# Who rounds the first inputs: one engine in turn, with the first values and the weight splits moved

**Profiler page.** One profiled execution on the slowest core, in us unless ns is written; L12 is line 12 of the kernel. 1 busy time (PEld: TensorE's weight loads), 2 busy tenths in 40 slices (PEclk: granted clock), 3 DMA queues, 4 the chain that ended last, 5 costly groups with the idle time before them and its releaser, 6 DMA issues. The chain is left out here.

```text
span 452.4 us, 6948 instructions; the slowest of 8 cores (446.0 to 452.4 us)
## 1 busy us (share of the span) xinstructions
PE 386.6 (85%) x2604; PEld 351.1 (78%) x2604; DVE 296.7 (66%) x602; ACT 252.8 (56%) x451; POOL 232.9 (51%) x229
## 2 busy tenths in 40 slices
PE   2998999997695786969989989799999999987482
PEld 2997888986684785959979979789989889976341
DVE  2276768697657766556867777577777767564444
ACT  3427173624317264565767777577878876665132
POOL 1436758264713369365745827726828733661230
PEclk9999999998889697688999999999999999999776
DMA  7722343010006202002303204101041211001000
GB/s 219 246 95 72 141 164 140 2 48 0 1 3 233 93 0 94 0 2 97 136 2 127 106 0 157 78 1 49 15 172 48 72 46 49 0 1 46 1 0 12
DMA packets 7376, 31.34 MB, mean 69 GB/s; under 512 B 2096, under 2 KB 2224, under 8 KB 5040
## 3 DMA queue, kind: packets, MB, share of 16 engines
q1 hardware_dynamic: 7344, 30.91, 19.1%
HBM read 30.77 MB, written 0.13 MB: 68 GB/s over the span
## 5 line engine op out<-in xcount | busy, mean ns | idle before, releaser
L135 PE MATMUL b_slot<-wb_hi,ctx_features_hi 128*128 128x256 f32 (+1 forms) x208 | 61.0, 293 | 1.0 <-PEq L152 1.0
L136 PE MATMUL b_slot<-wb_lo,ctx_features_hi 128*128 128x256 f32 (+1 forms) x208 | 58.8, 282 | 0.0
L137 PE MATMUL b_slot<-wb_hi,ctx_features_lo 128*128 128x256 f32 (+1 forms) x208 | 58.3, 280 | 0.0
L1460 PE MATMUL b_slot<-pT,vx 128*128 128x256 f32 (+1 forms) x208 | 50.8, 383 | 1.3 <-ACT rsum_rows L1060 1.1
L721 POOL TENSOR_TENSOR wb_lo<-wb_raw,wb_hi 128x1536 fp32r<-128x1536 f32 (+1 forms) x16 | 38.6, 2416 | 15.7 <-ACT wb_hi L715 15.7
L1460 PEld LDWEIGHTS b_slot<-pT,vx 128*128 128x128 f32 (+1 forms) x208 | 37.8, 191 | 6.3 <-issue 1.5
L1197 DVE TENSOR_REDUCE mxp<-b_slot 128x1 f32<-128x1024 f32 (+1 forms) x32 | 30.9, 986 | 15.5 <-PE b_slot L137 15.5
L1017 ACT ACTIVATE probs_cross<-b_slot,mxx 128x1024 f32<-128x1024 f32 (+1 forms) x32 | 29.4, 927 | 19.2 <-DVE mxx L1201 19.2
L135 PEld LDWEIGHTS b_slot<-wb_hi,ctx_features_hi 128*128 128x128 f32 (+1 forms) x208 | 38.6, 185 | 1.4 <-issue 1.2
L136 PEld LDWEIGHTS b_slot<-wb_lo,ctx_features_hi 128*128 128x128 f32 (+1 forms) x208 | 38.4, 185 | 0.5
L137 PEld LDWEIGHTS b_slot<-wb_hi,ctx_features_lo 128*128 128x128 f32 (+1 forms) x208 | 38.6, 186 | 0.0
(11 more groups left out here) (313 smaller groups left out, 1247.6 us busy)
## 6 DMA issues: line engine op xcount, KB each, us to landing
wb_raw<-dram_w_group SPq DMA_DIRECT2D x8, 1024.0 KB, 7.3
vg_raw<-dram_abc_vg SPq DMA_DIRECT2D x4, 1024.0 KB, 6.1
wp_raw<-dram_w_proj SPq DMA_DIRECT2D x8, 512.0 KB, 3.3
sqk_raw<-dram_abc_sqk SPq DMA_DIRECT2D x3, 768.0 KB, 5.4
wo_raw<-dram_abc_wo SPq DMA_DIRECT2D x4, 512.0 KB, 3.8
ff_raw<-dram_w_gate SPq DMA_DIRECT2D x2, 1024.0 KB, 6.3
ff_raw<-dram_w_up SPq DMA_DIRECT2D x2, 1024.0 KB, 5.3
ff_raw<-dram_w_down SPq DMA_DIRECT2D x2, 1024.0 KB, 5.3
```

The lines of the kernel that those rows point to most:

```text
L135: pe.matmul(out, lh, rh, start=first, stop=False, **kw)
L136: pe.matmul(out, lh, rl, start=False, stop=False, **kw)
L137: return pe.matmul(out, ll, rh, start=False, stop=last, **kw)
L1460: last = pe.matmul(at("OX", g)[:, 0, 0:2 * P], vx[g % 2][0:r, t], pT[m % 2][0:r, i], start=t == 0, stop=t == CT - 1)
```

**Starting point.**

- time, median of 3 runs: 454.99 us
- the profiled execution's own time: 454.44 us
- its span on the slowest core: 452.4 us
- PE, DVE, ACT, POOL busy: 386.6, 296.7, 252.8, 232.9 us
- PE busy and granted clock, 143.5 to 152.8 us: 4.66 of 9.30 us, 0.57
- the same, 152.8 to 170 us: 14.85 of 17.20 us, 0.93
- the same, 170 to 185 us: 11.42 of 15.00 us, 0.69
- the same, 185 to 200 us: 11.53 of 15.00 us, 0.84
- the same, 200 to 230 us: 29.03 of 30.00 us, 0.90

**Task.**

```python
def _div_clamp_fp8(x, scale):
    y = jnp.clip(x.astype(jnp.float32) / scale, -FP8_MAX, FP8_MAX)
    y = y.astype(jnp.bfloat16).astype(jnp.float32)
    return _fp8_roundtrip(y)

def _fp8_linear_pertensor(x, wq, w_scale, in_scale):
    xq = _div_clamp_fp8(x, in_scale)
    return jnp.einsum('bsi,oi->bso', xq * in_scale, wq) * w_scale

ln_out = _ln(hidden_states, ln_w, ln_b)
q = _ln(_fp8_linear_pertensor(ln_out, wq, wq_scale, q_in_scale).reshape(b, s, g, hpg, d), qln_w, qln_b)
k = _ln(_fp8_linear_pertensor(ln_out, wk, wk_scale, k_in_scale).reshape(b, s, g, d), kln_w, kln_b)
v = _fp8_linear_pertensor(ln_out, wv, wv_scale, v_in_scale).reshape(b, s, g, d)
core = _gqa(q, k, v).reshape(b, s, nh * d)
qx = _ln(_fp8_linear_pertensor(ln_out, wqx, wqx_scale, qx_in_scale).reshape(b, s, g, hpg, d), qxln_w, qxln_b)
kx, vx = jnp.split(jnp.einsum('bsi,oi->bso', cond, w_kv_x), 2, axis=-1)
kx = _ln(kx.reshape(b, sc, g, d), kxln_w, kxln_b)
xout = _gqa(qx, kx, vx.reshape(b, sc, g, d)).reshape(b, s, nh * d)
```

**Patch.** VectorE now does the whole rounding of own inputs, keys' inputs and values' inputs, in this order, the values' after the second half of the context keys is normed. The first group's values get a PSUM slot of their own ("V") and are projected after the first queries are turned. VectorE takes statistics and norms of the first queries and keys straight from PSUM, without ScalarE's copy and GpSimd's two operations. The load of group 1, its scaling and its centring come earlier, ScalarE's and GpSimd's splits of groups 1 and 2 stand at other places of their lists, and the first own scores go ahead of the first context scores.

```diff
@@ SyncE, stage one and two
+                elif i == KD:
+                    load_group(sp, wb, dram, 1)
...
-            load_group(sp, wb, dram, 1)
@@ PSUM slots
-        small("X", 0, 3), small("X", 1, 3)
+        small("X", 0, 3), small("V", 0), small("X", 1, 3)
@@ GpSimd
+            scale_group(pool, wb, 1)
             x_roots(0, 0)
-            round_fp8_finish(pool, y_all[:, 1], e_all[:, 1], wide_all[:, 1], xq_all[:, 1], s["rounded_v"], 0)
             low_group(pool, wb, 1, "ctx")
+            qk_roots(0)
             x_roots(0, 1)
-            qk_roots(0)
-            qk_normed(0)
-            scale_group(pool, wb, 1)
             x_roots(1, 0)
             low_group(pool, wb, 1, "own")
...
                 if g == 0:
+                    pool.wait_ge(s["qk_lo"], f + 1)
                     low_group(pool, wb, f + 1, "own")
                 if f + 1 < GROUPS:
                     low_group(pool, wb, f + 1, "ctx")
@@ ScalarE
+            def first_values_copied():
+                sl.wait_full(act, "V", 0)
+                act.activation(vs[0][:], at("V", 0)[:, 0, 0:TT * P].rearrange("p (t d) -> p t d", t=TT), ACT.Copy).then_inc(s["v_hi_done"], 1)
...
             high_group(act, wb, 1, "ctx")
-            inputs_copied(0)
...
             qk_turned(0)
+            first_values_copied()
+            high_group(act, wb, 1, "own")
             x_drained(1, 2)
             x_drained(1, 3)
-            high_group(act, wb, 1, "own")
...
-                if not project:
-                    high_group(act, wb, f + 1, "own")
...
-                if f + 1 < GROUPS:
+                if project and f + 1 < GROUPS:
                     high_group(act, wb, f + 1, "ctx")
...
                 elif more:
                     qk_turned(f)
+                    high_group(act, wb, f + 1, "own")
+                    high_group(act, wb, f + 1, "ctx")
@@ VectorE
+            def first_inputs():
+                heads = [at("P", 0)[:, 0, n * P:(n + 1) * P] for n in range(4)] + [at("P", 0)[:, 1, n * P:(n + 1) * P] for n in range(2)]
+                dve.wait_ge(s["first_qk"], 1)
+                for n in range(4):
+                    dve.bn_stats(qk_stats[:, n], heads[n])
+                sl.wait_full(dve, "P", 0)
...
+                dve.tensor_scalar(qk_mv[:, :, 1], qk_mv[:, :, 1], EPS, None, ALU.add).then_inc(s["qk_eps"], 1)
+                return heads
+            def first_inputs_normed(heads):
+                dve.wait_ge(s["qk_rms"], 1)
+                for n in range(6):
+                    last = dve.tensor_scalar(qk_raw[:, n], heads[n], qk_mv[:, n, 0:1], qk_rstd[:, n:n + 1], ALU.subtract, ALU.mult)
+                sl.release(last, "P", 0)
+            def first_values_low():
+                dve.wait_ge(s["v_hi_done"], 1)
+                sl.release(dve.tensor_tensor(flat(vs[1]), at("V", 0)[:, 0, 0:TT * P], flat(vs[0]).bitcast(F32), ALU.subtract), "V", 0)
...
             dve.wait_ge(s["memsets"], 1)
+            centre_group(dve, wb, 1)
...
             x_stats(0, 1)
-            centre_group(dve, wb, 1)
...
-            round_fp8_halfway(dve, y_all[:, 1], e_all[:, 1], s["rounded_v"], 0)
             round_fp8_halfway(dve, y_all[:, 0], e_all[:, 0], s["rounded"], 5)
             round_fp8_finish(dve, y_all[:, 0], e_all[:, 0], wide_all[:, 0], xq_all[:, 0], s["rounded"], 5)
             x_normed(0, 0)
+            first_heads = first_inputs()
             x_stats(0, 2)
             x_stats(0, 3)
-            inputs_stats(0)
+            first_inputs_normed(first_heads)
             x_split(0, 0)
             x_normed(0, 1)
+            round_fp8_halfway(dve, y_all[:, 1], e_all[:, 1], s["rounded_v"], 0)
+            round_fp8_finish(dve, y_all[:, 1], e_all[:, 1], wide_all[:, 1], xq_all[:, 1], s["rounded_v"], 0)
             x_stats(1, 0)
             x_split(0, 1)
-            own_tokens(1, x_res, picked, x_own[:, 0])
             x_stats(1, 1)
             qk_split(0)
+            first_values_low()
+            own_tokens(1, x_res, picked, x_own[:, 0])
@@ TensorE
             qk_turned(0)
+            first_values()
             x_projected(1, 2)
...
+                if g == 0:
+                    pe.wait_ge(s["qk_lo"], 1)
+                    self_scores(g)
                 scores(g, 0, 0)
-                self_scores(g)
+                if g:
+                    self_scores(g)
                 scores(g, 0, 1)
```

More of the change, by code:

```diff
@@ L772, in attention_two @@
                  "rounded_s rounded_x rounded_v part_ready own_ready hT_ready y_ready rounded ff_in ff_abs ff_inv ff_wide "
-                 "ff_done had_in had_copied")
+                 "ff_done had_in had_copied first_qk")
         s = {n: sem("b_" + n) for n in names.split()}
@@ L874, in qk_roots, with qk_centred @@
                 pool.tensor_tensor(qk_rstd[:], qk_mv[:, :, 1], neg_half[:, 0:6], ALU.pow).then_inc(s["qk_rms"], 1)
+            def qk_centred(f):
                 pool.tensor_tensor(qk_raw[:], qk_raw[:], qk_mv[:, :, 0].unsqueeze(2).broadcast_to([P, 6, P]), ALU.subtract).then_inc(s["qk_centred"], 1)
@@ L878, in qk_normed @@
                 pool.wait_ge(s["qk_rms"], f + 1)
-                pool.wait_ge(s["qk_centred"], f + 1)
+                pool.wait_ge(s["qk_centred"], f)
                 pool.tensor_tensor(qk_raw[:], qk_raw[:], qk_rstd[:].unsqueeze(2).broadcast_to([P, 6, P]), ALU.mult).then_inc(s["qk_normed"], 1)
@@ L932, in _ @@
                     qk_roots(f)
+                    qk_centred(f)
                     qk_normed(f)
@@ L985, in inputs_copied @@
                 act.activation(qk_raw[:, 4:6], kv[:, :, 0], ACT.Copy).then_inc(s["qk_copied"], 1)
-                if f:
-                    sl.wait_full(act, "OS", f - 1)
+                sl.wait_full(act, "OS", f - 1)
                 act.activation(vs[0][:], kv[:, :, 1], ACT.Copy).then_inc(s["v_hi_done"], 1)
@@ L1161, in x_split @@
                 sl.release(last, "XT", f, i)
+            def first_inputs():
[4 more added lines that the diff above has]
+                sl.wait_full(dve, "P", 0)
+                for n in range(4, 6):
+                    last = dve.bn_stats(qk_stats[:, n], heads[n])
+                last.then_inc(s["qk_stat"], 1)
+                dve.wait_ge(s["qk_stat"], 1)
+                for n in range(6):
+                    last = dve.bn_aggr(qk_mv[:, n], qk_stats[:, n])
+                last.then_inc(s["qk_stat"], 1)
+                dve.wait_ge(s["qk_stat"], 2)
+                dve.tensor_scalar(qk_mv[:, :, 1], qk_mv[:, :, 1], EPS, None, ALU.add).then_inc(s["qk_eps"], 1)
+                return heads
+            def first_inputs_normed(heads):
+                dve.wait_ge(s["qk_rms"], 1)
+                for n in range(6):
+                    last = dve.tensor_scalar(qk_raw[:, n], heads[n], qk_mv[:, n, 0:1], qk_rstd[:, n:n + 1], ALU.subtract, ALU.mult)
[3 more added lines that the diff above has]
+                sl.release(dve.tensor_tensor(flat(vs[1]), at("V", 0)[:, 0, 0:TT * P], flat(vs[0]).bitcast(F32), ALU.subtract), "V", 0)
             def inputs_stats(f):
@@ L1166, in inputs_stats @@
                 sl.release(dve.tensor_tensor(vs[1][:], kv[:, :, 1], vs[0][:].bitcast(F32), ALU.subtract), "P", f)
-                dve.wait_ge(s["qk_copied"], f + 1)
+                dve.wait_ge(s["qk_copied"], f)
                 for n in range(6):
@@ L1362, in inputs @@
                     for kd in range(KD):
-                        exact(pe, ps[:, 0, j * 2 * P:(j + 1) * 2 * P], xq_own[:, j, kd], head_cols(kd, 2 * j, HPG), kd == 0, kd == KD - 1)
+                        m = exact(pe, ps[:, 0, j * 2 * P:(j + 1) * 2 * P], xq_own[:, j, kd], head_cols(kd, 2 * j, HPG), kd == 0, kd == KD - 1)
+                if f == 0:
+                    m.then_inc(s["first_qk"], 1)
+                    pe.wait_ge(s["rounded"], 10)
+                    for t in range(TT):
+                        for kd in range(KD):
+                            m = exact(pe, ps[:, 1, t * P:(t + 1) * P], xq_all[:, 0, kd, t * P:(t + 1) * P], head_cols(kd, H_K, 1), kd == 0, kd == KD - 1)
+                    sl.filled(m, "P", f)
+                    return
                 for j, h in ((0, H_K), (1, H_V)):
-                    if f == 0:
-                        pe.wait_ge(s["rounded_v" if j else "rounded"], 5 if j else 10)
                     for t in range(TT):
@@ L1371, in inputs, with first_values @@
                 sl.filled(m, "P", f)
+            def first_values():
+                sl.wait_free(pe, "V", 0)
+                pe.wait_ge(s["rounded_v"], 5)
+                for t in range(TT):
+                    for kd in range(KD):
+                        m = exact(pe, at("V", 0)[:, 0, t * P:(t + 1) * P], xq_all[:, 1, kd, t * P:(t + 1) * P], head_cols(kd, H_V, 1), kd == 0, kd == KD - 1)
+                sl.filled(m, "V", 0)
             def x_projected(f, m):
@@ L1384, in qk_turned @@
                 sl.wait_free(pe, "QK", f)
-                pe.wait_ge(s["qk_normed"], f + 1)
+                if f == 0:
```

(5 more changed lines are left out.)

**Estimate beforehand.** TensorE was taken to be bound by other engines, through waits for rounded keys, normed probabilities and low queries. Gains of 3.2 + 1.6 + 3.3 - 0.4 = 7.7 us gave 447.3 us, between 444.5 and 450.5.

**Effect.** New time over old: 0.9741, so faster.

The changed kernel takes 443.36 us where the kernel before takes 455.58 us in the same comparison. The ratio is 0.9741, with a 95% interval from 0.972 to 0.9762: 11.8 us faster, between 10.8 and 12.7. The medians differ by 12.2 us, since they also count executions in which one die ran at a lower clock, and the ratio leaves those out. The forecast of 447.3 us had the direction; 443.36 us lies under its range.

What follows compares the result with a forecast made beforehand.

Steps and rivals of the forecast that it cites:

- the addition of 0.69 us: VectorE, beside GpSimd's rounding of the values: takes 1.66 us there; keys should need about 2.4 instead of about 5 us.
- the cast of 1.97 us: Second group's query split: held up by the weight split of 4.90 us, which moves behind it.
- the waits of TensorE: For rounded keys, GpSimd's normed probabilities, second group's low queries: 4.61, 3.58, 3.51 us; savings 3.2, 1.6, 3.3 us.
- The turning of the first probabilities: TensorE, after own scores come first and GpSimd splits the next weights early: about 4.8 us earlier.
- the sum: Whole kernel: three shortened TensorE waits less what is given back, 3.2 + 1.6 + 3.3 - 0.4 = 7.7 us.
- the third wait: TensorE, for the low halves of the second group's queries: 3.51 us should nearly vanish, 3.3 us won.
- the second wait: TensorE, for GpSimd's normed probabilities: 3.58 us should fall to about 2.0 us, 1.6 us won.
- 0.4 us were to be given back: Late weight split delays the next load, GpSimd may wait 1 to 2 us; with ScalarE's later rounding, 0.4 us allowed.
- The rival: Late load stops GpSimd, then ScalarE, for longer than the 8.1 us won: about 457 us; chance of slower 0.03.
- some more: VectorE's own rounding: centring of the next weights, no longer ahead of it, gives an unsized extra.

Runs made afterwards that it cites:

- first part alone: Changed kernel with the splits of group 2's weights put back where they were, leaving the start-of-stage changes: 447.2 us, ratio to before 0.9822.
- second part alone: Kernel before with only group 2's weight splits moved, ScalarE's after turning the second queries, GpSimd's after VectorE split them: 450.46 us, ratio 0.9898.

**Why the forecast was right in direction and too small.**

**The main cause of the gain.** TensorE waited for VectorE, and VectorE was held by GpSimd at two places: in the rounding of the keys' inputs and in the split of the second group's queries. The change takes GpSimd's operations away from both. Its first part alone (the start of the stage) took 447.2 us and its second part alone (the weight splits after the queries) 450.46 us, where the kernel before took 454.8 us beside them; together they took 443.36 against 455.58 us, 11.8 us by the ratio of 0.9741. In the mean of the cores the first probabilities are turned 5.0 us earlier, and putting the values' rounding back on GpSimd costs 3.5 us of that; the path from the second queries to the first scores of group 1 is 3.4 us shorter, and 2.5 us of that are GpSimd's split.

**Right: GpSimd holds VectorE.** The forecast said that the addition of 0.69 us had taken 1.66 us only because GpSimd worked beside it, and that the cast of 1.97 us stood in the shadow of a split. In the changed kernel they take 0.69 and 0.42 us. With the values' rounding put back on GpSimd, the second and third step of the keys' rounding and the addition behind them take 1.15, 1.19 and 1.63 us again instead of 0.29, 0.29 and 0.69 us, and the first key product comes 3.4 us later, with VectorE's own three steps for the values, 0.87 us, ahead of the keys again as well. With the splits of group 2 put back where they were, the cast takes 2.03 us. One row was read wrongly: the addition of 1.66 us ran from 146.88 to 148.54 us in the kernel before, when GpSimd's rounding of the values was over. What held it was the weight split next in GpSimd's list (kernel before, timeline, GpSimd):

```profile
145.55 1.15 POOL L675 TENSOR_TENSOR xq_all<-ff_raw,probs_cross 128x512 fp32r<-128x512 f32 x1
146.66 1.33 POOL L721 TENSOR_TENSOR wb_lo<-wb_raw,wb_hi 128x512 fp32r<-128x512 f32 x1
```

In the changed kernel this split starts at 143.74 us, when the keys' rounding is over. The Trainium skill, in "SBUF — State Buffer", section "Who interferes with whom", calls the ports that VectorE and GpSimd share an exclusive lock: where both need them, whoever issues first keeps them for the whole instruction while the other fully blocks. The traces agree: VectorE's 256 columns stood for 3.61 us beside a split of 3.50 us that had begun 0.04 us before.

**Right: the waits of TensorE.** They were to go from 4.61 to about 1.4 us, from 3.58 to about 2.0 us and from 3.51 us to nearly nothing. They are 1.29, 2.19 and 0 us. The turning of the first probabilities was to come 4.8 us earlier; it came 5.0 us earlier in the mean of the eight cores. That these agree so well is partly luck: the first key product came 4.0 us earlier and not 3.2, and from there to the probabilities 1.0 us was won and not 1.6.

**Wrong: the sum took each wait at its length.** The sum of 7.7 us, from waits of 3.2, 1.6 and 3.3 us less 0.4, has no term for the clock. Behind a wait TensorE can run on at its lower level: of the 16.90 us from the first probabilities to the second queries on core 0 of the kernel before, the mean granted clock was 0.62, between the levels of 1.2 and 2.4 GHz. With nothing removed from the kernel before, and 22 matmuls added so that TensorE was busy in two of the waits, that stretch took 13.23 us at a clock of 1.00, and the kernel was 3.3 us faster (451.6 us, ratio 0.9928). The Trainium skill, in "TensorE: Matmul & The Clock Gate", section "What's actually happening", says that the throttled clock is the default and that activity releases it; the filled waits agree. The change won a part of this. Behind the third wait, which it took away, all eight cores have a clock of 1.00 for the next 16.7 us, where the kernel before had 0.82 to 1.00. With the weight splits moved alone, which takes away that wait of 3.51 us and leaves the other two, the mean of the cores' spans fell by 5.5 us over the compared executions (449.6 to 444.1 us), and the time by 4.6 us, where the sum had 3.3 less 0.4 for it. Behind the second wait, which is 2.19 us long still, the stretch went from 15.7 to 14.5 us in the mean of the cores. This 1.2 us, which the sum did not have, is not shown to come from the shorter wait: with the wait as before it took 14.5 us where only a load was moved forward. Nor is all of it clock: three cores of the changed kernel pass it at 1.00 and need 14.1 us, not 13.2.

**Wrong: 0.4 us were to be given back.** The late split of group 2's weights was to delay the next load, and GpSimd to wait 1 to 2 us for it. The load that needs this split is that of group 4. In the changed kernel the split ends at 194.13 us. The load is issued at 198.94 us, since it stands in SyncE's list behind the load of the next output weights, which waits for another split of GpSimd's, ending at 198.01 us (timeline of the changed kernel, SyncE):

```profile
198.04 0.33 SPq L858 DMA_DIRECT2D wp_raw<-dram_w_proj  x1
198.42 0.43 SPq L869 DMA_DIRECT2D ff_raw<-dram_w_up  x1
198.94 0.38 SPq L688 DMA_DIRECT2D wb_raw<-dram_w_group  x1
```

GpSimd scales these weights at 230.26 us without a wait. So the late split did not decide when the load started. The rest of the kernel behind the first scores of group 1 became 0.5 us shorter, not longer: 0.9 us beside the sum. The rival, that this load would stop GpSimd and ScalarE and end at 457 us, did not come.

**Left out: the slowest core.** The sum was read on one core. VectorE stood behind the load of group 1's weights, ahead of its own rounding, for 3.71 us on core 4, for 1.40 us on core 0, for 1.96 to 2.68 us on three more, and for 0.33 to 0.83 us on the other three, whose first own product did not come later for it. The load moved forward alone, with nothing else changed, took 452.86 us, a ratio of 0.9959: 1.9 us, for which the forecast had put the earlier centring of these weights at an unpriced "some more".

**What adds up and what stays open.** By parts, the forecast had 3.2 + 1.6 = 4.8 us for the start of the stage, which alone won 8.1 us, and 3.3 - 0.4 = 2.9 us for the weight splits, which alone won 4.6 us. The early load, 1.9 us by itself, covers a part of the first difference. By points, the mean of the cores has 2.4 us more than the forecast (10.1 against 7.7): 0.2 up to the first probabilities, 1.2 from there to the second queries, 0.1 to the first scores of group 1, 0.9 behind them. The last 1.7 us, to 11.8, are between the mean of the cores in one execution and the slowest core in the compared runs. Over the compared executions the mean of the cores' spans fell by 10.5 us (449.6 to 439.0), the slowest core's by 11.8 us (452.9 to 441.2), and the time outside the slowest core's span went from 2.1 to 1.7 us; how this divides between the load, the clock and the rest was not separated. Of the 5.0 us at the first probabilities, 3.5 are the values' rounding, by the run that put it back, and 1.0 the early load, by the run that had it alone; the remaining 0.5 us of the norms from PSUM, the order of own scores and the early split of group 1 were not tried one by one.

**What to carry to other kernels.**

Before work is put on GpSimd beside VectorE, look in the timeline for operations of VectorE that end just after one of GpSimd's: what looked like 2.3 us of rounding taken over by GpSimd held VectorE, with the weight split behind it, for 2.7 us. Where TensorE waits for some microseconds, read the granted clock of the stretch behind the wait as well, and compare it with the same work's time at full clock; removing the wait can give back more than its length. Compare several cores and executions before a gain is put down to the clock, since the same wait left one stretch here at 0.62 on one core and at 0.88 on another. Read each wait on several cores too, since the slowest one sets the time and a late load did not hit all of them alike. Before a late operation is charged with delaying a load, look up which load waits for it and what else that load waits for.

**What the runs showed of the hardware.**

Added work made the kernel faster: 12 matmuls of 512 columns in a wait of 3.58 us and 10 in one of 3.51 us took the granted clock behind them from 0.62 to 1.00 and from 0.82 to 1.00 on core 0, and the time from 454.85 to 451.6 us. GpSimd can be the one that is held: its split of 512 columns took 2.20 us in the changed kernel, where VectorE's multiplication of 1,024 columns had started just before, and 1.31 us with the values' rounding back on GpSimd, where it started 0.23 us ahead of VectorE's addition (143.30 and 143.53 us). The lines are the changed kernel's timelines, VectorE and GpSimd:

```profile
143.57 1.22 DVE L1160 TENSOR_TENSOR kx_raw<-kx_raw,rx 128x1024 f32<-128x1024 f32 x1
...
143.74 2.20 POOL L723 TENSOR_TENSOR wb_lo<-wb_raw,wb_hi 128x512 fp32r<-128x512 f32 x1 [4.91 <-ACT wb_hi L717]
```
